# A graph layer with edges sorted on the chip: fewer reads of the run tables, and a ranking in 91 steps

## The diff under test

The run tables are read into 32 partitions, three reads instead of twelve, and VectorE's copies to boffT and daT take all four quarters from there. The ranking of a group takes 91 ticks instead of 99: grams, ranks and their ScalarE step begin four ticks earlier, look-ups and picks come every third tick instead of every fourth, and slots, permutation and decoding begin eight ticks earlier.

```diff
-    TICKS = 99
+    TICKS = 91
...
-                boffX = sb("boffX", [P, NB], F32, tables)
-                acX = sb("acX", [P, NB], F32, tables)
-                apX = sb("apX", [P, NB], F32, tables)
+                boffX = sb("boffX", [32, NB], F32, tables)
+                acX = sb("acX", [32, NB], F32, tables)
+                apX = sb("apX", [32, NB], F32, tables)
...
                 sp.wait_ge(s_rput, 112)
-                for w in range(4):
-                    q = slice(32 * w, 32 * w + RUNS + 1)
-                    sp.dma_start(boffX[q, :], run_dram[0, 0:RUNS + 1, 0:NB]).then_inc(s_rget, 16)
-                    sp.dma_start(acX[q, :], run_dram[1, 1:RUNS + 2, 0:NB]).then_inc(s_rget, 16)
-                    sp.dma_start(apX[q, :], run_dram[1, 0:RUNS + 1, 0:NB]).then_inc(s_rget, 16)
+                q = slice(0, RUNS + 1)
+                sp.dma_start(boffX[q, :], run_dram[0, 0:RUNS + 1, 0:NB]).then_inc(s_rget, 16)
+                sp.dma_start(acX[q, :], run_dram[1, 1:RUNS + 2, 0:NB]).then_inc(s_rget, 16)
+                sp.dma_start(apX[q, :], run_dram[1, 0:RUNS + 1, 0:NB]).then_inc(s_rget, 16)
...
 # VectorE, tick(g, k)
-                if 38 <= k < 38 + 4 * NLOOK and k % 4 == 2:
-                    pick(g, (k - 38) // 4)
-                if k == 64:
+                if 36 <= k < 36 + 3 * NLOOK and k % 3 == 0:
+                    pick(g, (k - 36) // 3)
+                if k == 56:
                     slots(g)
-                if 65 <= k < 65 + 3 * NEB:
-                    (hot_slots, hot_chunks, hot_values)[(k - 65) % 3](g, (k - 65) // 3)
-                if k == 98:
+                if 57 <= k < 57 + 3 * NEB:
+                    (hot_slots, hot_chunks, hot_values)[(k - 57) % 3](g, (k - 57) // 3)
+                if k == 90:
                     decode(g)
...
-                v.wait_ge(s_rget, 192)
+                v.wait_ge(s_rget, 48)
                 link(v.tensor_tensor(acX[:, :], acX[:, :], apX[:, :], ALU.subtract))
                 for w in range(4):
                     q = slice(32 * w, 32 * w + 32)
-                    link(v.tensor_copy(boffT[q, :], boffX[q, :].rearrange("p (s w) -> p s w", w=4)[:, :, w]))
-                    link(v.tensor_copy(daT[q, :], acX[q, :].rearrange("p (s w) -> p s w", w=4)[:, :, w]))
+                    link(v.tensor_copy(boffT[q, :], boffX[:, :].rearrange("p (s w) -> p s w", w=4)[:, :, w]))
+                    link(v.tensor_copy(daT[q, :], acX[:, :].rearrange("p (s w) -> p s w", w=4)[:, :, w]))
...
 # TensorE, tick(g, k)
-                if 26 <= k < 26 + NGRAM:
-                    gram(g, k - 26)
-                if 29 <= k < 29 + NGRAM:
-                    rank(g, k - 29)
-                if 36 <= k < 36 + 4 * NLOOK and k % 4 == 0:
-                    look(g, (k - 36) // 4)
-                if 68 <= k < 68 + 3 * NEB:
-                    permute(g, (k - 68) // 3, (k - 68) % 3)
+                if 22 <= k < 22 + NGRAM:
+                    gram(g, k - 22)
+                if 25 <= k < 25 + NGRAM:
+                    rank(g, k - 25)
+                if 35 <= k < 35 + 3 * NLOOK and k % 3 == 2:
+                    look(g, (k - 35) // 3)
+                if 60 <= k < 60 + 3 * NEB:
+                    permute(g, (k - 60) // 3, (k - 60) % 3)
...
 # ScalarE, tick(g, k)
-                if 27 <= k < 27 + NGRAM:
-                    equal(g, k - 27)
+                if 23 <= k < 23 + NGRAM:
+                    equal(g, k - 23)
```

## The computation

```python
# x (50000, 256) f32; src, dst, edge_type (50000,) int32; weights (7 * 256, 256) f32
h = jnp.maximum(_layernorm(x, axis=-1), 0.0)
index = src * 7 + edge_type
gathered = h[dst]
sums = jax.ops.segment_sum(gathered, index, num_segments=50000 * 7)
cnt = jax.ops.segment_sum(jnp.ones((50000,)), index, num_segments=50000 * 7)
mean = sums / jnp.maximum(cnt, 1.0)[:, None]
out = x + mean.reshape(50000, -1) @ weights
```

## The kernel as it stood

| | us |
|---|---|
| median of 3 runs | 1391.34 |
| the profiled execution's own time | 1393.21 |
| its span | 1391.8 |
| first group: twenty one-hot writes (oh) begin | 25.65 |
| first group: picks begin at | 65.10, 68.87, 72.46, 76.05, 78.66, 80.11, 81.55 |
| VectorE idle before the second, third and fourth pick | 2.36, 2.18, 2.18 |
| first group: gidx written | 113.84 |
| later gidx writes, first and last | 278.68, 611.8 |
| GpSimd waits for gidx in the chunk loop | 9.27 and 8.54 |
| gathers: first and last start | 114.4, 772.9 |
| step of the last stage | about 5.6 |

### Its profile

How to read it: one execution, slowest core, us unless ns; L and a number is a source line. 1 busy time by engine, 2 the same in 40 slices (tenths; PEclk the granted TensorE clock), 3 DMA queues, 4 the chain that set the end, 5 groups by cost and what they waited for, 6 DMA issues and landing times. The chain is left out here.

```text
span 1391.8 us, 28331 instructions
## 1 busy us (share of the span) xinstructions
PE 1130.7 (81%) x9095; PEld 925.2 (66%) x9095; DVE 947.3 (68%) x2811; ACT 880.1 (63%) x1889; POOL 847.2 (61%) x828
## 2 busy tenths in 40 slices
PE   1563999788997989997588928888888888888885
PEld 0452678676786767886477727777777776777774
DVE  7688749587495874973365327777777777777774
ACT  1412878588775887876578835666655666665563
POOL 2005757566576765777477167767766776676650
PEclk9965899989999999999799959999999999999998
DMA  5131556965478654765678438989988888888852
GB/s 122 47 91 55 146 145 192 212 169 156 135 186 219 179 149 137 187 170 162 201 227 266 160 108 257 299 288 296 300 289 287 286 292 292 291 291 290 295 191 86
DMA packets 136245, 283.65 MB, mean 204 GB/s; under 512 B 28452, under 2 KB 84150, under 8 KB 135606
## 3 DMA queue, kind: packets, MB, share of 16 engines
q0 software_dynamic: 45056, 108.54, 29.5%
q1 hardware_dynamic: 76980, 122.09, 28.9%
q10 hardware_dynamic: 14066, 51.21, 9.2%
HBM read 198.78 MB, written 106.69 MB: 219 GB/s over the span
## 5 line engine op out<-in xcount | busy, mean ns | idle before, releaser
L468 POOL DMA_INDIRECT xg<-in_x_dram,gidx x416 | 449.4, 1080 | 313.1 <-DVE gidx L704 120.8
L489 POOL DMA_INDIRECT yw<-y_by_slot,wbeg_i x392 | 387.4, 988 | 187.4 <-issue 131.1
L1258 ACT ACTIVATE sel<-sel,wgt 128x128 f32<-128x128 f16 x784 | 337.2, 513 | 231.6 <-DVE wgt L884 231.6
L923 PE MATMUL pY<-W,hT 128*128 x1664 | 441.4, 389 | 13.1 <-ACT yb L1238 11.6
L923 PEld LDWEIGHTS pY<-W,hT 128*128 128x128 f32 x1664 | 290.9, 195 | 42.3 <-issue 18.7
L1224 ACT ACTIVATE h<-xg,nmr,rstd 128x256 f32<-128x256 f32 x416 | 246.6, 593 | 20.4 <-DVE nmr L746 20.4
L1050 PE MATMUL pT<-identf,h 128*128 128x128 f32 x832 | 167.6, 284 | 50.7 <-ACT hT L1231 47.2
L1238 ACT ACTIVATE yb<-pY 128x512 f32<-128x512 f32 x208 | 124.2, 597 | 131.5 <-PE pY L923 106.1
L923 PE MATMUL pT<-yw,sel 128*128 128x256 f32 x784 | 193.7, 390 | 0.1
L923 PE MATMUL pY<-yw,sel 128*128 128x256 f32 (+1 forms) x784 | 191.8, 387 | 0.0
L732 DVE BATCH_NORM_STATS2 st<-xg 128x6 f32<-128x256 f32 x416 | 162.6, 413 | 22.2 <-DMA xg<-in_x_dram,gidx 21.3
(11 more groups left out here) (210 smaller groups left out, 1439.9 us busy)
## 6 DMA issues: line engine op xcount, KB each, us to landing
y_by_slot<-yb SPq DMA_DIRECT2D x208, 258.0 KB
xs<-in_x_dram SPq DMA_DIRECT2D x97, 512.0 KB, 6.5
out_dram<-ob ACTq DMA_DIRECT2D x97, 512.0 KB, 6.7
ST<-digits SPq DMA_DIRECT2D x4, 2734.4 KB
xg<-in_x_dram,gidx POOLq DMA_INDIRECT x416, 3.7
yw<-y_by_slot,wbeg_i POOLq DMA_INDIRECT x392
W<-in_L_gnn_weights_dram SPq DMA_DIRECT2D x2, 896.0 KB, 14.2
ST<-digits SPq DMA_DIRECT2D x4, 195.3 KB
```

Source lines behind the costliest of these rows:

```text
L468: pool.indirect_dma_start(xg[:, k, :], None, x, bass.IndirectOffsetOnAxis(ap=gidx[:, c:c + 1], axis=0), bounds_check=last_node, oob_is_err ...
L489: pool.indirect_dma_start(yw[0:CAP, j, w, :, :].rearrange("p r c -> p (r c)"), None, y_dram[:, :], bass.IndirectOffsetOnAxis(ap=wbeg_i[0:C ...
L923: return pe.matmul(o, a, b, skip_group_check=True, **k)
L1258: act.activation(sel[:, s % 2, a, :], sel01[:, s % 3, :, a], ACT.Copy, scale=wgt[:, s % 2, a:a + 1]).then_inc(s_sel, 1)
```

## Expected

Up to about 800 us, TensorE was taken to limit during rankings and GpSimd's gathers otherwise, both stopping at the table reads. 1391 - 16 (hole) - 3 (first group) + 2 (later groups) = 1374 us, range 1364 to 1385.

## On the chip

New time over old: 0.9829, so faster.

The changed kernel takes 1367.66 us, the median of 4 runs (1365.81 to 1369.89), beside 1392.34 us before (the runs of the first section and one more). The ratio is 0.9829, with a 95% interval of 0.9802 to 0.9855: 23.8 us less. Measured once more on another occasion it gives 0.9822. The intervals of this document reach 0.14 to 0.27% to either side, and smaller differences are not told apart here.

A forecast was written before the change was run, and what follows sets the result against it.

The forecast's parts named there:

- The reads hold the queue, and three of them fit in what the six pairs bridge: Run-table reads on SyncE's queue: three at 2.7 us take about 8 us, under the 16 us bridged; the hole should close.
- The hole is worth 16 us: Chunk loop at the table reads: GpSimd regains 13.3 us and most of 3.7 us of low-clock waiting, -16 us.
- What makes the reads slow: Twelve run-table reads, 638.8 to 660.2 us on SyncE's queue: up to about 2.7 us each once the queue is full.
- The first group's order saves 3 us: First group's ranking, where nothing else runs: about three grams of 0.9 us leave the chain, -3 us.
- The order of the three later groups, ranked inside the chunk loop, gives nothing and costs 2 us: Later groups' ranking: same work in fewer steps, no gain; TensorE work that overlapped the digit load precedes it, +2 us.
- GpSimd's two waits for a later group's table gidx (9.3 and 8.5 us) are worth nothing: Later groups: tables come 8 steps earlier and both waits go, but statistics never starve just after, so nothing is counted.
- The way to the other side: Last hole comes from table writes and stores and stays; each digit hole grows 5 us: about 1399 us; chance of slower 0.04.

## Afterwards

### Why the prediction was right, and where it was too small

The main cause of the measured 23.8 us is the hole that the reads of the run tables made in the chunk loop. Before, twelve reads of 29 rows went row after row, one packet of 1568 bytes every 0.063 us (25 GB/s), for 28.6 us. SyncE was held by issuing them for 21.4 us and issued no y store meanwhile, and of the six stores that it then issued, sixteen packets of 256 each waited until the last read packet. The six buffer pairs of yb ran out, and TensorE stood still for 18.4 us. With the three reads alone the kernel was 23.3 us faster (ratio 0.9833, 0.9807 to 0.9859; 21.6 us by the medians), and its trace, level with the one before at chunk 312 of 416, was 20.8 us ahead at chunk 325 and 21.2 at the last chunk.

- **The reads hold the queue, and three of them fit in what the six pairs bridge: right.** The three took 7.2 us where about 8 were predicted, and the one wait on a y store left in that stretch is 1.5 us instead of 21.4. The pairs bridge less than the 16 us of the prediction: before, VectorE was out of them at 650.0 us, 11.2 us behind the first read.
- **The hole is worth 16 us: too small, and the step that missed.** The estimate added GpSimd's longest wait for h (13.3 us) and most of the 3.7 us that it waits while the clock is low. All of GpSimd's waits for h from chunk 312 to the last gather came to 29.4 us before and 9.2 us after, with the whole change and with the three reads alone: 20.2 us came back, and the trace of the three reads alone shows 20.8. Left out were two waits further on, 2.2 and 1.0 us at 699 and 705 us, beside VectorE's chain over the tables; they go too.
- **What makes the reads slow: only half seen.** The prediction took up to 2.7 us a read (the longest issue took 2.96) as the price of a read and put the gain down to nine reads fewer. With all twelve kept and each split into 28 rows and one row, 24 transfers, the kernel took 1371.59 us, as fast as with three, 1371.54 us. The price was that of the row count of 29. The Trainium skill, page DMA: Bandwidth & Descriptors, section Why a DMA increments its semaphore by 16 and not by 1, has the rule by which 29 rows run on one DMA engine and 28 on fourteen; the packets of the two traces (0.063 and 0.011 us apart) agree with it.
- **The first group's order saves 3 us: right.** VectorE's waits before the second, third and fourth pick fell from 2.36, 2.18 and 2.18 us to 1.75, 1.61 and 1.61, the first pick came 0.95 us earlier and the last 3.1 us. gidx is written at 110.76 us and not at 113.84. With the order changed in that group alone, beside the three reads, the time fell by 3.5 us, within the intervals of the two kernels; 5.1 us, outside them, separate the whole change from the one without it.
- **The order of the three later groups, ranked inside the chunk loop, gives nothing and costs 2 us: borne out as to nothing, open as to the cost.** With it and the three reads the kernel took 1373.76 us, ratio 0.9859, beside 0.9833 for the three reads alone: no gain, and a cost that the intervals do not separate from zero. The way named for it, larger holes at the two digit loads, has a trace of support: TensorE's waits for hT there come to 23.8 to 27.2 us in the four traces with the new order in these groups and to 22.5 to 24.7 us in the four with the old. What grew more is VectorE's wait for the look-ups, from 24.1 to 65.0 us, which the prediction did not have.
- **GpSimd's two waits for a later group's table gidx (9.3 and 8.5 us) are worth nothing: right.** The kernel with them took 1368.07 us, those without them 1367.66 and 1368.65; GpSimd waits for h instead, 12.6 us where gidx and h together took 14.3.
- **The way to the other side (the hole stays, 1399 us): did not come.** Table writes and stores alone leave no hole: with the three reads alone GpSimd's longest wait for h in that stretch is 0.3 us.

The sum of 1374 us against 1367.66 us is off by 6.3 us: about 4.8 of it is the hole (20.8 for 16), up to 2 the loss booked for the later groups. The measured time is 3.7 us above the lower end of the stated range: where the hole comes from was right, its term about a quarter too small.

### What to carry to other kernels

A small transfer on a queue that stores share is costed by how it is served, not by its bytes: look in the trace for stretches in which the sixteen DMA engines together move as little as the 20 to 28 GB/s seen here. Try another row count before restructuring anything: here 28 rows and one in place of 29 gave back as much as taking nine of the twelve reads out. When an engine is held up by a hole, count its waits until it is back at its steady pace, not the longest one; and a wait that another wait of equal length stands behind is worth nothing.

### What the runs showed of the hardware

- A read of 29 rows of 1568 bytes from HBM took about 2.4 us of its queue (28.6 us for twelve), its packets 0.063 us apart (25 GB/s); as 28 rows and one row, twelve of them took 8.3 us beside the gathers. The first four of the twelve issues cost SyncE 0.26 to 0.31 us each; the other eight 1.7 to 3.0 us each, so the issuing engine is held as well.
- Stores of 256 packets issued behind these reads started 240 packets each at once and the other sixteen only behind the last read packet, 0.04 to 0.06 us apart. A reader of a store's landing waits for those sixteen.
- After the 18.4 us in which TensorE did nothing, the granted clock was 0.53 over 672 to 680 us and 1.00 over 680 to 690 us: about the 1.2 GHz level, then 2.4 GHz. A chunk's four weight matmuls took 2.07, 1.92, 1.26 and then 1.03 us. With the hole closed the stretch of 640 to 660 us stands at 1.00 throughout.
